# Causal block mask moved from TensorE to spare contraction rows and GpSimd, and expert chunks cut by slot instead of by batch

### Which function is being tuned?

```python
def attention(x, context, Wq, Wk, Wv, Wo, bo):          # 16 heads of 16
    q, k, v = x @ Wq.T, context @ Wk.T, context @ Wv.T   # split by head
    scores = einsum('bhqd,bhkd->bhqk', q, k) / sqrt(16)
    scores = where(tril(ones(t, kv_t)), scores, -inf)
    return merge(einsum('bhqk,bhkd->bhqd', softmax(scores), v)) @ Wo.T + bo

def ffn(x, gate_w, w_gate, w_up, w_down):                # 8 experts, inner 1024
    affinity = softmax(einsum('bsd,ed->bse', x, gate_w)).transpose(0, 2, 1)
    gating, idx = top_k(affinity, 128)                   # of 512 tokens
    x_in = x[bidx, idx]
    h = silu(x_in @ w_gate[e].T) * (x_in @ w_up[e].T)
    return zeros_like(x).at[bidx, idx].add(gating[..., None] * (h @ w_down[e].T))

x = x + tanh(g_xattn[0]) * attention(layernorm(x), ctx, ...)
x = x + tanh(g_ffn[0]) * ffn(layernorm(x), ...)
```

### What does the change do?

- The mask matmul is gone. `qs` and `ks` have 128 rows instead of 98. The 30 new rows are constants whose product is a large negative number in the diagonal block, in steps of five positions; the diagonal block alone is multiplied over all 128 rows, and the rest of the tile is a matmul of its own over 98 rows. Two DMAs copy the constants from two small tiles that GpSimd makes at the start, ahead of the list of pieces on SyncE.
- What the steps of five leave unmasked, GpSimd sets to zero in the exponentials: four selects of 128 x (4 x 128) f32 for each group of heads. "pv" waits for them, each key tile for its own.
- A chunk of an expert is now 32 slots of all 16 batches. Four rounds of top-k come before the first chunk, four before the second, and four each stand between the `up` pieces of the first and the second chunk. Slots are turned onto partitions by VectorE's 32 x 32 transposes.
- Row numbers and gates are copied for each chunk, and the first scatter of an expert waits for all those of the expert before.

```diff
+SUB = 5
+MASK_ORDER = [0, 1, 3, 2]
+MASKED_AFTER = {7: (0,), 8: (1, 3), 9: (2,)}
...
-    qs = sb(ctx, "qs", [ROWS, GROUPS, GH, T], BF16)
-    ks = sb(ctx, "ks", [ROWS, GROUPS, GH, T], BF16)
+    qs = sb(ctx, "qs", [P, GROUPS, GH, T], BF16)
+    ks = sb(ctx, "ks", [P, GROUPS, GH, T], BF16)
+    tail_of = {n: sb(ctx, f"{n}_tail", [P, P], BF16) for n in ("q", "k")}
...
+            sp.wait_ge(tails_made, 6)
+            for n, to, first in (("q", qs, ROWS), ("k", ks, STACK)):
+                dst = to[first:P, :, :, :].rearrange("p g h (j c) -> p (g h j) c", c=P)
+                sp.dma_start(dst, tail_of[n][first:P, :].unsqueeze(1).broadcast_to(
+                    [P - first, GROUPS * GH * NT, P])).then_inc(tails, 16)
             rounds(sp, piece)
...
                             dst = sc_bank[SC_BANK[k]]
-                            nc.tensor.matmul(dst[:, at:at + PWIDTH[j]], ks[:, gr, h0 + h, j * P:(j + 1) * P],
-                                             qs[:, gr, h0 + h, j * P:T], start=True, stop=False)
-                            last = nc.tensor.matmul(dst[:, at:at + P], identb[:, :], mask_kq[:, :],
-                                                    start=False, stop=True)
+                            last = nc.tensor.matmul(dst[:, at:at + P], ks[:, gr, h0 + h, j * P:(j + 1) * P],
+                                                    qs[:, gr, h0 + h, j * P:(j + 1) * P], start=True, stop=True)
+                            if PWIDTH[j] > P:
+                                last = nc.tensor.matmul(
+                                    dst[:, at + P:at + PWIDTH[j]], ks[0:ROWS, gr, h0 + h, j * P:(j + 1) * P],
+                                    qs[0:ROWS, gr, h0 + h, (j + 1) * P:T], start=True, stop=True)
...
                 elif kind == "pv":
+                    wait(pe, zeroed, n * NT + MASK_ORDER.index(j) + 1)
                     if j == 0:
-                        wait(pe, exp_done, (n + 1) * NSC)
...
-            nc.vector.memset(ks[STACK:ROWS, :, :, :], 1.0).then_inc(cast, 1)
...
+                elif kind == "sc" and p[3] in MASKED_AFTER:
+                    gr, k = p[2], p[3]
+                    wait_apart(pool, exp_done, count(b, GROUPS, gr) * NSC + k + 1, passed["pool"])
+                    for j in MASKED_AFTER[k]:
+                        block = prob[:, gr % 2, :, POFF[j]:POFF[j] + P]
+                        nc.gpsimd.affine_select(out=block, in_=block, compare_op=ALU.is_ge, fill=0.0, base=0,
+                                                pattern=[[0, GH], [1, P]], channel_multiplier=-1).then_inc(zeroed, 1)
...
             piece(-1, ("ln1", 0, 1))
+            nc.gpsimd.memset(tail_of["q"][:, :], 1.0).then_inc(tails_made, 1)
+            nc.gpsimd.memset(tail_of["k"][:, :], 0.0).then_inc(tails_made, 1)
+            pool.wait_ge(tails_made, 2)
+            nc.gpsimd.affine_select(out=tail_of["k"][:, :], in_=tail_of["k"][:, :], compare_op=ALU.is_ge, fill=NEG,
+                                    base=-1 - SUB * (STACK + 1), pattern=[[-1, P]], channel_multiplier=SUB)\
+                .then_inc(tails_made, 1)
...
+                later = is_first(e) and c + 2 < CHUNKS
+                if not later:
+                    order += [("columns", *aft)] + [("gather", *aft, s) for s in range(CHUNK)]
                 for it in range(IT):
                     order.append(("up", e, par, c, it))
+                    if later and it % 2 == 0:
+                        order.append(("round", e, par, c, (c + 2) * PER_CHUNK + it // 2))
...
+                if later:
+                    order += [("slice", *aft), ("columns", *aft)] + [("gather", *aft, s) for s in range(CHUNK)]
...
+    BEFORE = ([("load", 0, 0, 0, n) for n in PARTS] + [("weights", 0, 0, 0, k) for k in range(8)]
+              + [("round", 0, 0, 0, r) for r in range(PER_CHUNK)] + [("slice", 0, 0, 0), ("columns", 0, 0, 0)]
+              + [("gather", 0, 0, 0, s) for s in range(CHUNK)] + [("tok", 0, 0, 0, s) for s in range(CHUNK)]
+              + [("weights", 0, 0, 0, k) for k in range(8, WJOBS)] + [("load", 1, 1, 0, n) for n in PARTS]
+              + [("round", 0, 0, 1, r) for r in range(PER_CHUNK, 2 * PER_CHUNK)]
+              + [("slice", 0, 0, 1), ("columns", 0, 0, 1)] + [("gather", 0, 0, 1, s) for s in range(CHUNK)])
...
+            def top_slice(c):
+
+                at = slice(c * SLICE, (c + 1) * SLICE)
+                nc.vector.tensor_copy(top_atf[:, at], top_at[:, at]).then_inc(S["at_float"], 1)
+                nc.vector.transpose(top_t[:, at], top[:, at]).then_inc(S["top_turned"], 1)
+                dve.wait_ge(S["at_float"], c + 1)
+                nc.vector.transpose(top_att[:, at], top_atf[:, at]).then_inc(S["at_turned"], 1)
...
```

More of the change, by code:

```diff
@@ L166, in flamingo @@
         identb = sb(stack, "identb", [P, P], BF16)
-        aff = sb(stack, "aff", [P, NT, EXPERTS * BATCH], F32)
+        aff = sb(stack, "aff", [P, NT, BATCH * EXPERTS], F32)
         tanh_g = sb(stack, "tanh_g", [P, 2], F32)
@@ L185, in attention @@
     masked = sb(ctx, "masked", [P, 2, T], F32)
-    mask_kq = sb(ctx, "mask_kq", [P, P], BF16)
     wT = {n: sb(ctx, f"{n}T", [P, 2, NH2, D], BF16) for n in ("wq", "wk", "wv", "wo")}
@@ L234, in attention @@
     w_loaded = {n: sem(f"{n}_loaded") for n in ("wq", "wk", "wv", "wo", "gate_w")}
-    gates_loaded, consts, cast, turned, hi_taken, evac, tanh_done, bias_done = (
-        sem(n) for n in ("gates_loaded", "consts", "cast", "turned", "hi_taken", "evac", "tanh_done", "bias_done"))
+    gates_loaded, consts, cast, turned, hi_taken, evac, tanh_done, bias_done, tails, tails_made = (
+        sem(n) for n in ("gates_loaded", "consts", "cast", "turned", "hi_taken", "evac", "tanh_done", "bias_done", "tails",
+                         "tails_made"))
     order = [(n, o) for n in ("wq", "wk", "wv", "wo") for o in range(NH2)]
-    CONSTS = 11
+    CONSTS = 9
+    TAILS = 32
     def turned_weights(name, o, i, r, src_bank):
@@ L262, in attention @@
     max_filled, max_read = sem("max_filled"), sem("max_read")
-    sc_filled, exp_done = sem("sc_filled"), sem("exp_done")
+    sc_filled, exp_done, zeroed = sem("sc_filled"), sem("exp_done"), sem("zeroed")
     pv_filled, pv_read = sem("pv_filled"), sem("pv_read")
@@ L408, in _ @@
             pe.wait_ge(evac, n + 1)
-            pe.wait_ge(cast, 2)
+            pe.wait_ge(cast, 1)
             def piece(body, p):
@@ L439, in piece @@
                         wait(pe, mrow_loaded[gr], count(b, 32, 32))
+                        if isinstance(b, int) and b == 0 and gr == 0:
+                            pe.wait_ge(tails, TAILS)
                     wait(pe, exp_done, count(b, GROUPS * NSC, gr * NSC + SC_BEFORE[k] + 1))
@@ L723, in piece @@
                     wait(dve, lrec_done, count(b, 1, 1))
-                    dst = aff[:, :, :].rearrange("p i (e b) -> p i e b", b=BATCH)
-                    dst = dst[:, :, :, b:b + 1] if isinstance(b, int) else dst[:, :, :, bass.ds(b, 1)]
-                    nc.vector.tensor_tensor(dst.rearrange("p i e o -> p i (e o)"), lexp[:, :, :],
+                    cols = slice(b * EXPERTS, (b + 1) * EXPERTS) if isinstance(b, int) else bass.ts(b, EXPERTS)
+                    nc.vector.tensor_tensor(aff[:, :, cols], lexp[:, :, :],
                                             lrec[:, :, :].broadcast_to([P, NT, EXPERTS]),
                                             ALU.mult).then_inc(aff_done, 1)
-            nc.vector.memset(ks[STACK:ROWS, :, :, :], 1.0).then_inc(cast, 1)
             dve.wait_ge(consts, CONSTS)
@@ L804, in _ @@
             nc.gpsimd.memset(mask_qk[:, :], 0.0).then_inc(consts, 1)
-            nc.gpsimd.memset(mask_kq[:, :], 0.0).then_inc(consts, 1)
             nc.gpsimd.memset(gwT[:, :, EXPERTS:32], 0.0).then_inc(consts, 1)
@@ L809, in _ @@
             nc.gpsimd.memset(causal[:, :], 0.0).then_inc(consts, 1)
-            pool.wait_ge(consts, 7)
+            pool.wait_ge(consts, 6)
             nc.gpsimd.affine_select(out=causal[:, :], in_=causal[:, :], compare_op=ALU.is_ge, fill=NEG,
@@ L817, in _ @@
                                     base=0, pattern=[[-1, P]], channel_multiplier=1).then_inc(consts, 1)
-            nc.gpsimd.affine_select(out=mask_kq[:, :], in_=mask_kq[:, :], compare_op=ALU.is_ge, fill=NEG,
-                                    base=0, pattern=[[1, P]], channel_multiplier=-1).then_inc(consts, 1)
             pool.wait_ge(consts, CONSTS)
             piece(-1, ("ln1", 0, 1))
+            nc.gpsimd.memset(tail_of["q"][:, :], 1.0).then_inc(tails_made, 1)
[4 more added lines that the diff above has]
+                .then_inc(tails_made, 1)
+            nc.gpsimd.affine_select(out=tail_of["q"][:, :], in_=tail_of["q"][:, :], compare_op=ALU.is_ge, fill=0.0,
+                                    base=SUB * ROWS, pattern=[[1, P]], channel_multiplier=-SUB)\
+                .then_inc(tails_made, 1)
+            pool.wait_ge(tails_made, 4)
+            nc.gpsimd.memset(tail_of["k"][STACK:ROWS, :], 1.0).then_inc(tails_made, 1)
```

(73 more changed lines are left out.)

### What does the profiler show before the change?

One profiled execution on the slowest core, in us unless ns is written; L12 is line 12 of the kernel. 1 busy time (PEld: TensorE's weight loads), 2 busy tenths in 40 slices (PEclk: granted clock), 3 DMA queues, 4 the chain that ended last, 5 costly groups with the idle time before them and its releaser, 6 DMA issues.

```text
span 2006.9 us, 41634 instructions
## 1 busy us (share of the span) xinstructions
PE 1847.0 (92%) x13800; PEld 1091.3 (54%) x13800; DVE 1122.4 (56%) x2745; ACT 898.1 (45%) x1716; POOL 709.5 (35%) x636
## 2 busy tenths in 40 slices
PE   3799999999999999992599999999999999999997
PEld 1455555555555555551256556565555656566565
DVE  3667787788887778766543443434333433434332
ACT  1355555555556555562243343433333333433332
POOL 4234444444444444223324233332424233342322
PEclk9799999999999999996799999999999999999999
DMA  4655565555555655526456454664545646444322
GB/s 128 147 143 144 162 166 154 155 149 161 156 161 161 167 158 163 132 82 154 132 103 125 81 98 85 115 122 85 99 81 95 122 74 120 94 73 90 58 28 26
DMA packets 378619, 238.32 MB, mean 119 GB/s; under 512 B 260600, under 2 KB 360064, under 8 KB 378496
## 3 DMA queue, kind: packets, MB, share of 16 engines
q1 hardware_dynamic: 353920, 203.14, 41.0%
q0 software_dynamic: 24576, 33.57, 10.6%
HBM read 118.63 MB, written 58.72 MB: 88 GB/s over the span
## 4 chain that ended last, share of the span: by engine, by line
PE 48%; DVE 2%; DMA 2%; issue 1%; POOL 0%; ACT 0%; DVEq 0%; POOLq 0%
PE bank L1037 11%; PE bank L1038 10%; PE bank L1039 10%; PE bank L1055 5%; PE bank L1053 5%; PE bank L1054 5%; DMA out<-y,row_now 1%; DVE top_at L1106 1%; DVE work L1109 1%; DVE top L1104 1%; POOL out L997 0%; DVE h L1144 0%; DMA tokT<-rows 0%; ACT y L1091 0%; POOL rows L989 0%
## 5 line engine op out<-in xcount | busy, mean ns | idle before, releaser
L558 ACT ACTIVATE prob<-bank 128x512 f32<-128x512 f32 x640 | 372.5, 597 | 221.6 <-PE bank L448 210.4
L997 POOL DMA_INDIRECT out<-y,row_now x128 | 201.6, 1575 | 661.4 <-ACT y L1091 637.1
L1144 DVE TENSOR_TENSOR h<-bank,silu 128x512 f32<-128x512 f32 x256 | 176.3, 689 | 341.4 <-PE bank L1039 340.4
L645 DVE CUSTOM_DVE_ANT_0 masked<-bank,causal 128x384 f32<-128x384 f32 (+1 forms) x512 | 299.3, 617 | 44.9 <-PE bank L428 44.1
L1083 ACT ACTIVATE h<-h 128x512 bf16<-128x512 f32 x256 | 161.1, 629 | 348.7 <-DVE h L1144 348.7
L428 PE MATMUL bank<-ks,qs 96*128 96x128 bf16 (+3 forms) x1024 | 277.8, 307 | 29.9 <-DMA ks<-k_parts 25.8
L1053 PE MATMUL bank<-downT,h 128*128 128x256 bf16 x1024 | 279.1, 273 | 0.0
L1054 PE MATMUL bank<-downT,h 128*128 128x256 bf16 x1024 | 279.1, 273 | 0.0
L1055 PE MATMUL bank<-downT,h 128*128 128x256 bf16 x1024 | 279.1, 273 | 0.0
L1147 DVE TENSOR_TENSOR h<-h 128x512 bf16<-128x512 f32 x256 | 177.2, 692 | 179.5 <-ACT h L1083 179.5
L446 PE MATMUL bank<-qs,ks 98*128 98x512 bf16 (+3 forms) x1024 | 268.4, 301 | 3.0 <-DMA qs<-m_sb 2.2
(11 more groups left out here) (144 smaller groups left out, 2784.0 us busy)
## 6 DMA issues: line engine op xcount, KB each, us to landing
qs<-q_parts SPq DMA_DIRECT2D x384, 64.0 KB, 2.7
ks<-k_parts SPq DMA_DIRECT2D x384, 64.0 KB, 2.7
q_parts<-q_sb SPq DMA_DIRECT2D x32, 384.0 KB, 3.1
k_parts<-k_sb SPq DMA_DIRECT2D x32, 384.0 KB, 3.2
x_t<-in_x SPq DMA_DIRECT2D x16, 512.0 KB, 4.1
ctx_t<-in_ctx SPq DMA_DIRECT2D x16, 512.0 KB, 4.9
res_t<-in_x SPq DMA_DIRECT2D x16, 512.0 KB, 5.6
out<-x SPq DMA_DIRECT2D x16, 512.0 KB, 3.0
```

Of the source, the lines that this page charges most:

```text
L558: nc.scalar.activation(prob[:, gr % 2, h0:h0 + nh, POFF[tiles[0]]:POFF[tiles[0]] + w], sc_bank[SC_BANK[k]][:, 0:nh * w].rearrange("p (h w) ...
L645: nc.vector.tensor_tensor_reduce(masked[:, k % 2, 0:w], max_bank[max_at(gr, k)][:, 0:w], causal[:, T - w:T], 1.0, LOWEST, ALU.add, ALU.max ...
L997: nc.gpsimd.indirect_dma_start(out_rows, bass.IndirectOffsetOnAxis(ap=row_now[:, par, CHUNK * c + s:CHUNK * c + s + 1], axis=0), y[:, c % ...
```

### How long did it take before?

| what | before |
|---|---|
| median of three runs | 2008.08 us |
| the profiled execution | 2008.71 us, its span 2006.9 us |
| TensorE busy, share of the span | 1847.0 us, 92% |
| VectorE, ScalarE, GpSimd busy | 1122.4, 898.1, 709.5 us |
| the mask matmul, line 448, 128 columns | 1024 of them, mean 220 ns each, overlapping |
| score matmul ahead of it, line 446 | 1024 of them, 512 to 128 columns |
| GpSimd select over 128 x 512 f32 (line 811, once) | 604 ns |
| VectorE `h` product, line 1144 | 256, mean 689 ns, 341.4 us idle before them |
| VectorE `h` rest, line 1147 | 256, mean 692 ns, 179.5 us idle before them |
| ScalarE `h` cast, line 1083, between the two | 256, mean 629 ns |
| ScalarE waiting for the mask matmul before its exponential, 120 to 880 us | 183.8 us, 192 times |

### What happened to the run time?

New time over old: 0.9833, so faster.

The changed kernel took 1976.06 us (1973.03 to 1978.13 in four runs) against 2008.89 us, a ratio of 0.9833 with a 95% interval of 0.9815 to 0.9851: 33 us less, where 44 us less had been forecast. The profiled execution took 1977.7 us, its span 1975.8 us. TensorE is busy 1804.9 us of it, VectorE 1135.3, ScalarE 889.4, GpSimd 866.8 us.

The account below looks back on a forecast made before the run. Attention was taken as bound by TensorE, busy 755.26 of 780 us. From 2008 us, 36 us came off for attention and 10 net for the experts, and 2 were added for constants: 1964 us, range 1942 to 1986.

Parts of the forecast that it names:

- TensorE's saving: Attention: 1024 mask matmuls dropped, about 60 us, and 768 short ones added, some 6 us, leave TensorE about 54 us less.
- What of it reaches the end: Attention: two thirds of TensorE's saving, 36 us, were counted as shortening the kernel.
- The step that failed: Attention: 256 selects add 155 us to GpSimd but end before the products needing them, but for one group in four; cost nothing.
- The reason given for the loss: Attention: VectorE, 79% busy, would reach 84%; ScalarE's exponentials take about 0.6 us behind two banks, so some slots already wait.
- The start of the experts: Ahead of the first expert matmul: four rounds end near 937.5, GpSimd is held until 941.7; TensorE starts near 955, 22 us earlier.
- Rounds between up pieces: Experts: eight rounds move between up pieces; a pair and a round take 6.4 us against 5.1, so about 12 us go back.
- The way to the other side: Attention and experts: GpSimd's in-order list delays selects, 64 groups wait about 1 us, rounds cost 30 us: 2022 us; slower, chance 0.03.

### Why the total came near and two of its terms did not

**Main cause of the outcome.** The kernel went from 2008.89 to 1976.06 us because TensorE's wait ahead of the experts shrank by 20.8 us (50.85 to 30.09 us from the turn of the affinities to the first expert matmul), because a wait of VectorE for scatters, most or all of 10.9 us in the later experts, went away, and because attention gained 10.7 us; the top-k rounds moved between the up pieces took 9.6 us back, the start 1.6 us. The sum is 31.2 us, the difference of the profiled spans 31.1 us.

**TensorE's saving, near.** Dropping 1024 mask matmuls of 0.06 us and adding 768 short ones was put at 54 us of TensorE's work. In four steady batches TensorE was busy 205.11 of 211.0 us before and 192.81 of 206.0 us after. At 52.75 and 51.57 us a batch that is 51.3 and 48.3 us of work: 3.0 us less a batch, 48 us in all.

**What of it reaches the end, wrong: 36 us forecast, 10.7 us measured.** The step that failed is "the selects end several units before the products that need them, but for one group in four, so I take nothing for them". The exception was named, and it occurs once in each of 16 batches. There the select stands in GpSimd's list behind 1.8 us of work on the next batch's q (its second and third bf16 part), and the product waits 1.66 us instead of 0.59. With the selects left out the kernel took 1959.59 us and a steady batch 50.46 instead of 51.57 us, by estimate 18 us over 16 batches. With as many selects on a scratch tile that nobody waits for it took 1959.28 us; with that work on q moved behind the selects, all waits in place, 1965.21 us and 50.67 us a batch. So it isn't the 155 us of new GpSimd work but where they stand in its list. The Trainium skill, "PSUM — Partial Sum Buffer", section "Engine vs sequencer instructions", says that GpSimd's queue is a strict FIFO; the trace agrees, since the select started at 494.39 us, as the work on q ended, with no idle time ahead of it.

**The first batches, not foreseen.** Steady batches became 1.18 us shorter, which over 16 would be 19 us. The rest was lost early: by the fourth batch the changed kernel was 3.9 us behind the kernel before (a product with v at 287.32 against 283.38 us), although it had less to do; from there to the turn of the affinities it gained 13.0 us. One wait of TensorE for the loads of k took 5.0 us there, and the granted clock up to 290 us was 0.92 against 0.95. With the six loads of q issued ahead of those of k the same product came at 273.11 us and the kernel took 1964.85 us; without selects as well, 266.97 us and 1942.15 us. The waits for loads and the lower clock went away together, and no run separates them. Two later falls of the clock, at 443 and 702 us, made the batch after each 1.6 us longer (754.54 less 701.41 is 53.1 us, against 51.6).

**The reason given for the loss, not shown.** A third of the saving was written off to VectorE and ScalarE, busy 79% and waiting behind two banks. In size that is near what a steady batch shows once the select's wait is gone: 2.3 of 3.0 us arrive (52.75 to 50.46 us). The chain from the last bf16 part of k through its store and twelve loads, which SyncE issues 0.46 us apart, looks like the limit, as TensorE's wait for it grew from 10.5 to 22.6 us; from the issue of the store to the first maxima it took 12.7 us in both kernels (508.28 to 521.03 us before, 508.66 to 521.40 us after). But with the loads of q ahead that wait fell to 0.4 us and a steady batch still took 51.58 us: 13 us of waiting came back at VectorE's `yq`. What holds the last 0.7 us of a steady batch was not found. The kernel with both changes turns the affinities at 881.79 us, against 926.41 us before; it leaves a few masked positions in, so not all of these 45 us are to be had.

**The start of the experts, right.** 22 us earlier were forecast, 20.8 measured. GpSimd was held by the up weights as forecast, to 932.9 us, the row numbers were ready at the same time, and the first gather followed at 933.21 us.

**Rounds between up pieces, near.** Forecast 12 us from 6.4 us of VectorE's chain for a pair of pieces against 5.1 us of TensorE; measured 9.6 us. Eight times 1.3 us are 10.4 and not 12, and the pair took 6.9 us in the trace (956.50 to 963.41 us between two products after a round), which would be 14 us. So the two sizes behind this term were off, and why less arrived was not tested.

**The rest of the experts, missed.** Nothing was forecast after the first expert. But in the kernel before VectorE copied the row numbers of the whole next expert at once, early in the second chunk of the running one, over a table still in use by scatters just issued, and so waited until the last of the expert before had landed: 92.1 us of idle time in six waits, of which 9.8 us reached TensorE. The change copies chunk by chunk, each two chunks ahead of its use. The copy that stands in the second chunk is now that of the running expert's own last chunk, and it needs only scatters of one expert earlier; the trace shows no wait for them. With that wait put back alone the kernel took 1986.61 us, 9 to 11 us more, and VectorE and TensorE showed the same pair of waits, seven times. The diff holds the term, but not in the formula alone: `(e - 1) * 2 * 16` became `(2 * (e - 2) + c // 2 + 1) * 16`, which for an expert's last chunk is the same number. What moved is the place in the schedule at which it is waited for.

The forecast of 1964 us was 12 us low: 25 us too much for attention, 13 us too little for the experts. Two errors of opposite sign brought it near, and that is luck. The way to the other side that was thought of, waits of 1 us in all 64 groups, had the right kind of cause; it struck one group in four. Its price of 2022 us doesn't add up either: 36 us of gain gone and 18 us more for the rounds give 2018.

### What carries over to other kernels?

- Work added to an engine off the critical path is priced by its place in that engine's list, not by its length: look up, for the tightest consumer, what stands ahead of it. Here 155 us of selects that nobody waited for cost nothing, and one piece of 1.8 us ahead of them cost 13 us.
- A sum of waits doesn't say what a stage costs. Compare the length of a steady batch: the longest wait, 22.6 us for loads, went to 0.4 us, and the steady batch stayed at 51.6 us. What was gained came from the first four batches, which averages over the stage hide.
- When the bounding engine gets work taken away, look at the granted clock as well: new waits came with short falls of it, which the kernel before did not have in the same stretch.
- In a diff that reorders chunks, ask of each semaphore wait where in the schedule it now stands, and how long ago what it waits for was issued. The value alone can be unchanged; the place can be worth as much as the part that was meant.

### What did the runs show of the hardware?

- 256 more instructions of 0.63 us on GpSimd, which raised it from 42% (308.46 of 730 us without selects) to 62% busy, slowed the kernel by nothing measurable: 1959.28 against 1959.59 us.
- They did slow one operation of VectorE. The normalised rows of the second norm (128 x 256, written from `x`, four a batch) took 403 ns in the median without selects, at most 424; with the selects on GpSimd, on a scratch tile that nobody waits for, 708 ns. In the trace of the changed kernel the slow ones began while a select was running. The maxima and the reads of PSUM beside them kept their length (547 and 685 ns).
- More than half of a wait that was taken away came back elsewhere, and in a steady batch nearly all of it: with the loads of q issued earlier, 22.2 us of TensorE's waiting for loads went and 13.2 us of waiting for `yq` came, from 120 to 840 us, and the batch kept its 51.6 us.
- Small VectorE operations at the start of the experts depended on what GpSimd did. In the first slice, while GpSimd took the rests of the up weights (four operations of 1.12 us), the cast of the places, the gates and the row numbers (128 x 32) took 1.13, 0.94 and 1.20 us; in the second slice, whose last two began after GpSimd was done with the down weights, 0.60, 0.22 and 0.19 us. No run isolates this. The Trainium skill, "SBUF — State Buffer", section "SBUF: two separate sides", says that VectorE and GpSimd share a port pair under an exclusive lock that is held for a whole instruction, which VectorE takes in a 2-port mode or, against a GpSimd operation that reads SBUF, with two SBUF inputs. These times and those of the norm fit that; which mode VectorE was in, no trace shows.
